# Routing weights of the first expert layer by DMA from DRAM in place of a spreading matmul, and another top-two in the second router

### Which function is being tuned?

```python
# block one: rw (4096, 64) holds 8 routing weights per token, zero elsewhere
expert_out = jax.vmap(lambda gw_, uw_, dw_: _mlp(x, gw_, uw_, dw_))(Wg, Wu, Wd)   # silu(x@gw.T) * (x@uw.T) @ dw.T
out = jnp.einsum('eth,te->th', expert_out, rw) + _mlp(x, Sg, Su, Sd)
# block two
probs = jax.nn.softmax(x @ router_w + router_b, axis=-1)       # 9 columns
top_v, top_i = jax.lax.top_k(probs, 2)
gates = jnp.sum(jax.nn.one_hot(top_i, 9) * top_v[..., None], axis=-2)
```

### What was edited?

Layer one's weights are no longer cut into three bf16 parts. They are transposed in fp32, kept in SBUF and written to a DRAM tensor `rw_fm` of 64 rows by 4096 tokens. For each tile and chunk SyncE then copies, for every expert that owns rows of the tile, that expert's 512 numbers from DRAM to each of its rows in SBUF (four slots of 128 x 512 fp32). VectorE multiplies the up result by that into PSUM, and then by the silu. In block two's router the ranks by comparing all pairs are replaced by `max` and `match_replace`.

```diff
@@ route0
-            pe.wait_ge(cut, 1)
-            pe.wait_ge(T["ffn0_loaded"], 16 * FFN0_LOADS)
-            def turn(c, k):
...
-                        mm = pe.matmul(ps[0:PARTS * EHALF, 2 + 2 * (k % 2) + g, t * P:(t + 1) * P],
-                                       parts[:, ds(CT * c + t, 1), g, :, :].rearrange("p o i e -> p (o i e)"), T["ident_bf"][:],
-                                       start=True, stop=True)
...
+            for c in range(CHUNKS):
+                pe.wait_ge(weighted, 1 + c // (CHUNKS // 2))
+                if c >= 4:
+                    pe.wait_ge(tr_kept[c % 2], c // 2 - 1)
+                for t in range(CT):
+                    mm = pe.transpose(ps[0:EXPERTS, 2 + c % 4, t * P:(t + 1) * P], w1[:, (CT * c + t) * EXPERTS:(CT * c + t + 1) * EXPERTS],
+                                      T["ident"][:])
+                mm.then_inc(tr_done, 1)
...
+            for c in range(CHUNKS):
+                sp.wait_ge(tr_kept[c % 2], c // 2 + 1)
+                sp.dma_start(cols(T["rw_dram"], c), cols(rw_fm, c)[0:EXPERTS]).then_inc(rw_out, 16)
+            sp.wait_ge(rw_out, 16 * CHUNKS)
@@ experts, SyncE
+def owners(j):
+    rows = range(P * j, P * (j + 1))
+    return [(max(HIDDEN * e, rows[0]) - rows[0], min(HIDDEN * (e + 1), rows[-1] + 1) - rows[0], e)
+            for e in range(rows[0] // HIDDEN, rows[-1] // HIDDEN + 1)]
...
+            def load_rb(c, j):
+                if j >= ROUTED_TILES:
+                    return
+                if c > 0 or j >= RB_SLOTS:
+                    sp.wait_ge(gu_done, ROUTED_TILES * c + j - RB_SLOTS + 1)
+                s = j % RB_SLOTS
+                for first, last, e in owners(j):
+                    sp.dma_start(rb[first:last, s, :], T["rw_dram"][e:e + 1, c * CHUNK:(c + 1) * CHUNK].broadcast_to([last - first, CHUNK]))\
+                        .then_inc(rb_in[s], 16)
             for j in range(HT):
                 sp.wait_ge(wl_done, j + 1)
                 sp.dma_start(split[j], w_slots[slot_of(j)].bitcast(F32)).then_inc(split_out[slot_of(j)], 16)
+                load_rb(0, j)
...
                     sp.wait_ge(ur_done, HT * c + j - 3)
                     sp.dma_start(w_slots[slot_of(j)].bitcast(F32), split[j]).then_inc(split_in[slot_of(j)], 16)
+                    load_rb(c, j)
@@ experts, TensorE
                 mm = three(ps[0:r, UB[j % 2], :], w_slot(j, 0, 1), w_slot(j, 1, 1), h_hi[:], h_lo[:])
-                if j < ROUTED_TILES:
-                    mm = pe.matmul(ps[:, RB[j % 2], :], sel[0:PARTS * EHALF, j % HALF_TILES, :],
-                                   rw[0:PARTS * EHALF, j // HALF_TILES, ds(c * CHUNK, CHUNK)], start=True, stop=True)
                 mm.then_inc(ur_done, 1)
@@ experts, VectorE, router of block two
-                s.done(v.tensor_tensor(pairs(above), pa, pb, ALU.is_gt), False)
-                s.done(v.tensor_tensor(pairs(equal), pa, pb, ALU.is_equal))
...
-                s.done(v.tensor_tensor(above, above, equal, ALU.add))
-                s.done(v.tensor_reduce(rank[:].rearrange("p t e -> p (t e)"), above.rearrange("p (g e) -> p g e", e=E1), AX.X, ALU.add))
...
+                for t in range(CT):
+                    s.done(v.max(top[:, t, :], pr[:, t, :]), t == CT - 1)
...
+                s.done(v.memset(top[:, :, TOP1:8], UNMATCHED))
+                v.sem_inc(router_turn, 1)
+                for t in range(CT):
+                    s.done(v.match_replace(out=w1[:, t, :], in_to_replace=top[:, t, :], in_values=pr[:, t, :],
+                                           imm_value=TAKEN), t == CT - 1)
@@ experts, VectorE, a tile of layer one
-                    dve.wait_ge(silu_done, g + 1)
                     dve.wait_ge(ur_done, g + 1)
-                    product = gu[0:r, j % 2, :] if j < ROUTED_TILES else hm[0:r, slot(j), :]
-                    ins = v.tensor_tensor(product, ps[0:r, UB[j % 2], :], act_g[0:r, j % 2, :], ALU.mult)
                     if j < ROUTED_TILES:
-                        ins.then_inc(gu_done, 1)
+                        s = j % RB_SLOTS
+                        dve.wait_ge(rb_in[s], 16 * rb_loads(s, ROUTED_TILES) * c + 16 * rb_loads(s, j + 1))
+                        v.tensor_tensor(ps[:, RB[j % 2], :], ps[0:r, UB[j % 2], :], rb[:, s, :], ALU.mult).then_inc(gu_done, 1)
+                        dve.wait_ge(silu_done, g + 1)
                         dve.wait_ge(gu_done, ROUTED_TILES * c + j + 1)
-                        v.tensor_tensor(hm[:, slot(j), :], ps[:, RB[j % 2], :], gu[:, j % 2, :], ALU.mult).then_inc(hm_done, 1)
+                        v.tensor_tensor(hm[:, slot(j), :], ps[:, RB[j % 2], :], act_g[:, j % 2, :], ALU.mult).then_inc(hm_done, 1)
```

More of the change, by code:

```diff
@@ L798, in route0 @@
         den, rden = sb("r0_den", [P, TILES]), sb("r0_rden", [P, TILES])
-        parts = sb("r0_parts", [P, TILES, 2, PARTS, EHALF], BF16)
+        rw_fm = T["rw"][:].rearrange("p a t -> p (a t)").bitcast(F32)
         gate_w, gate_b = sb("r0_gw", [P, EXPERTS]), sb("r0_gb", [P, EXPERTS])
@@ L807, in route0 @@
         step = sem("r0_step")
-        cut = sem("r0_cut")
         weighted = sem("r0_weighted")
-        upper_cut = sem("r0_upper_cut")
-        rest_ready = sem("r0_rest_ready")
         tr_done = sem("r0_tr_done")
         tr_kept = [sem(f"r0_tr_kept{g}") for g in range(2)]
+        rw_out = sem("r0_rw_out")
         block = ctx.enter_context(nc.Block())
@@ L843, in _ @@
             routed = ROUTED_TILES * D
-            sp.dma_start(T["sel"][0:PARTS * EHALF], A["sel"]).then_inc(T["ffn0_loaded"], 16)
             sp.dma_start(T["w_d"][:, 0:routed], A["wd"]).then_inc(T["ffn0_loaded"], 16)
             sp.dma_start(T["w_d"][0:SHARED_ROWS, routed:HT * D], A["sd"]).then_inc(T["ffn0_loaded"], 16)
+            for c in range(CHUNKS):
+                sp.wait_ge(tr_kept[c % 2], c // 2 + 1)
+                sp.dma_start(cols(T["rw_dram"], c), cols(rw_fm, c)[0:EXPERTS]).then_inc(rw_out, 16)
+            sp.wait_ge(rw_out, 16 * CHUNKS)
         over = lambda u: slice(u * TILES * EXPERTS // 2, (u + 1) * TILES * EXPERTS // 2)
-        half = lambda t, u: t[:, over(u)].rearrange("p (t e) -> p t e", e=EHALF)
-        part = lambda i, u: parts[:, u * TILES // 2:(u + 1) * TILES // 2, :, i, :].rearrange("p t g e -> p (t g) e")
         @block.tensor
@@ L874, in _ @@
             run(pe, step_)
-            pe.wait_ge(cut, 1)
-            pe.wait_ge(T["ffn0_loaded"], 16 * FFN0_LOADS)
-            def turn(c, k):
[L880 to L884, removed]
-                        mm = pe.matmul(ps[0:PARTS * EHALF, 2 + 2 * (k % 2) + g, t * P:(t + 1) * P],
-                                       parts[:, ds(CT * c + t, 1), g, :, :].rearrange("p o i e -> p (o i e)"), T["ident_bf"][:],
-                                       start=True, stop=True)
-                mm.then_inc(tr_done, 1)
[L890 to L895, removed]
+            for c in range(CHUNKS):
[5 more added lines that the diff above has]
+                                      T["ident"][:])
+                mm.then_inc(tr_done, 1)
         @block.scalar
@@ L917, in _ @@
                 nc.scalar.activation(lg[:, over(u)], lg[:, over(u)], ACT.Sigmoid).then_inc(scored, 1)
[L919 to L926, removed]
-                act.wait_ge(tr_done, c + 1)
[L928 to L933, removed]
+            for c in range(0, CHUNKS, 2):
+                act.wait_ge(tr_done, c + 1)
+                nc.scalar.activation(cols(rw_fm, c)[0:EXPERTS], ps[0:EXPERTS, 2 + c % 4, :], ACT.Copy).then_inc(tr_kept[0], 1)
         @block.vector
@@ L998, in _ @@
                     .then_inc(weighted, 1)
[L1000 to L1011, removed]
-                dve.wait_ge(tr_done, c + 1)
[L1013 to L1018, removed]
+            for c in range(1, CHUNKS, 2):
+                dve.wait_ge(tr_done, c + 1)
+                v.tensor_copy(cols(rw_fm, c)[0:EXPERTS], ps[0:EXPERTS, 2 + c % 4, :]).then_inc(tr_kept[1], 1)
 ROUTED_TILES = EXPERTS * HIDDEN // P
@@ L1041 @@
 TOP1 = 2
-EARLY_LOADS = ("wqkv", "wo", "wr", "b_r1", "less9", "sel1")
-FFN0_LOADS = len(EARLY_LOADS) + 5
-ROUTER_STEPS = 16
+EARLY_LOADS = ("wqkv", "wo", "wr", "b_r1", "sel1")
+FFN0_LOADS = len(EARLY_LOADS) + 4
+ROUTER_STEPS = 20
 WG, WU, WD = 0, HIDDEN_ALL, 2 * HIDDEN_ALL
@@ L1053, with rb_loads @@
 W_SLOTS = 5
+RB_SLOTS = 4
+def owners(j):
+    rows = range(P * j, P * (j + 1))
+    return [(max(HIDDEN * e, rows[0]) - rows[0], min(HIDDEN * (e + 1), rows[-1] + 1) - rows[0], e)
+            for e in range(rows[0] // HIDDEN, rows[-1] // HIDDEN + 1)]
+def rb_loads(slot, j):
+    return sum(len(owners(i)) for i in range(j) if i % RB_SLOTS == slot)
 def slot_of(j):
@@ L1104, in experts @@
     wqkv, wo, wr = (T[k] for k in ("wqkv", "wo", "wr"))
-    sel = T["sel"]
     with ExitStack() as ctx:
@@ L1138, in experts @@
         pr, w0, w1 = (sb(f"e_{n}", [P, CT, E1]) for n in ("pr", "w0", "w1"))
-        rank = w1
-        above = nt[:].rearrange("p t d -> p (t d)")[:, 0:CT * E1 * E1]
```

(51 more changed lines are left out.)

### What did one profiled run look like?

How to read it: one execution, slowest core, us unless ns; L and a number is a source line. 1 busy time by engine, 2 the same in 40 slices (tenths; PEclk the granted TensorE clock), 3 DMA queues, 4 the chain that set the end, 5 groups by cost and what they waited for, 6 DMA issues and landing times. The chain is left out here.

```text
span 2075.9 us, 25471 instructions
## 1 busy us (share of the span) xinstructions
PE 1825.3 (88%) x7668; PEld 1083.9 (52%) x7668; DVE 1454.5 (70%) x2624; ACT 812.9 (39%) x1501; POOL 682.3 (33%) x610
## 2 busy tenths in 40 slices
PE   2888888851899999989899899998997998999999
PEld 1455455541566656556556465565564554555555
DVE  5776666548666686986968969869689577554444
ACT  1466565631433324324233243332432543443333
POOL 2011111100000491943737718447376076000000
PEclk9988887855799999999999999999998998999999
DMA  7544343010223353323333233333331000000000
GB/s 262 153 115 108 102 116 94 26 70 0 77 106 115 99 175 99 97 78 96 86 87 96 76 96 87 87 96 85 87 97 31 1 5 6 6 6 5 5 5 5
DMA packets 101223, 157.84 MB, mean 76 GB/s; under 512 B 11221, under 2 KB 49454, under 8 KB 97929
## 3 DMA queue, kind: packets, MB, share of 16 engines
q1 hardware_dynamic: 97495, 154.65, 25.3%
q10 hardware_dynamic: 1586, 1.30, 0.2%
q0 software_dynamic: 2048, 0.79, 0.2%
HBM read 123.27 MB, written 33.42 MB: 75 GB/s over the span
## 5 line engine op out<-in xcount | busy, mean ns | idle before, releaser
L1293 PE MATMUL psum<-e_hhi,e_ring 128*128 128x512 f32 x704 | 480.6, 683 | 40.9 <-DVE e_hm L1736 32.0
L1548 ACT ACTIVATE e_gu<-psum 128x512 f32<-128x512 f32 (+1 forms) x368 | 219.0, 597 | 668.1 <-PE psum L1295 527.4
L1302 PE MATMUL psum<-e_hm,w_d 128*128 128x512 f32 (+1 forms) x736 | 383.9, 604 | 14.8 <-DVE e_x L1665 12.2
L1732 DVE TENSOR_TENSOR e_gu<-psum,e_gu 128x512 f32<-128x512 f32 x352 | 241.3, 686 | 185.4 <-PE psum L1332 170.3
L1800 POOL TENSOR_TENSOR e_prod<-e_state,e_phi 128x512 f32<-128x512 f32 x256 | 356.2, 1430 | 5.5 <-DVE e_y L1605 3.2
L1768 DVE TENSOR_TENSOR e_hm<-psum,e_gu 128x512 f32<-128x512 f32 x256 | 175.3, 689 | 206.0 <-ACT e_gu L1573 154.3
L1294 PE MATMUL psum<-e_hhi,e_ring 128*128 128x512 f32 x704 | 282.6, 401 | 0.0
L1295 PE MATMUL psum<-e_hlo,e_ring 128*128 128x512 f32 x704 | 281.7, 400 | 0.0
L1412 PE MATMUL psum<-e_hm,w_gu 128*128 128x512 f32 x512 | 266.8, 607 | 8.6 <-DVE e_hm L1768 3.5
L1573 ACT ACTIVATE e_gu<-psum 128x512 f32<-128x512 f32 x256 | 152.4, 597 | 287.1 <-PE psum L1295 260.8
L1736 DVE TENSOR_TENSOR e_hm<-psum,e_gu 128x512 f32<-128x512 f32 x352 | 243.6, 692 | 12.1
(11 more groups left out here) (238 smaller groups left out, 2482.9 us busy)
## 6 DMA issues: line engine op xcount, KB each, us to landing
e_ring<-w_split SPq DMA_DIRECT2D x308, 256.0 KB, 2.6
qk_parts<-at_part SPq DMA_DIRECT2D x96, 192.0 KB, 2.7
w_split<-e_ring SPq DMA_DIRECT2D x44, 256.0 KB, 2.0
at_qs<-qk_parts SPq DMA_DIRECT2D x16, 576.0 KB
at_ks<-qk_parts SPq DMA_DIRECT2D x16, 576.0 KB
w_gu<-in_w SPq DMA_DIRECT2D x2, 2048.0 KB, 10.6
sel_buf_r<-w_split SPq DMA_DIRECT2D x14, 256.0 KB, 2.6
w_gu<-in_wg SPq DMA_DIRECT2D x1, 2904.0 KB
```

The source lines that it names most:

```text
L1293: pe.matmul(out, w_hi, x_hi, start=first, stop=False)
L1302: mm = pe.matmul(ps[:, ACC, :], weights_at(T, WD + P * j, P)[0:rows(j), :], hm[0:rows(j), slot(j), :], start=(j == 0), stop=(j == HT - 1))
L1548: a(act_g[0:r, j % 2, :], ps[0:r, GB[j % 2], :], ACT.Silu).then_inc(silu_done, 1)
L1732: ins = v.tensor_tensor(product, ps[0:r, UB[j % 2], :], act_g[0:r, j % 2, :], ALU.mult)
```

### What were the times without the change?

| | |
|---|---|
| time, median of 3 runs | 2077.13 us (2068.6 to 2082.84) |
| the profiled execution's own time | 2077.66 us |
| its span | 2075.9 us |
| mean granted TensorE clock | 0.926 of full |
| busy: TensorE, VectorE, ScalarE, GpSimd | 1825.3, 1454.5, 812.9, 682.3 us |
| layer one's router | 431 to 532 us of the span |
| 560 to 580 us (first chunk of the experts): TensorE busy, matmuls, VectorE busy, clock, DMA | 20.00 us, 74, 13.71 us, 1.00, 0.28 at 106 GB/s |
| 800 to 900 us: TensorE, VectorE, GpSimd busy, clock | 94.28, 80.62, 58.89 us, 0.97 |
| 1000 to 1100 us: the same | 90.63, 78.45, 47.84 us, 0.95 |
| 1100 to 1200 us: the same | 90.51, 88.70, 73.20 us, 0.95 |
| reads of split weights, 308 of 256 KB | 2.6 us from issue to landing |

### What did the forecast say?

TensorE was taken to set the pace in layer one's expert tiles, with VectorE nearly full and GpSimd's recurrence keeping its length. Sum: 2077 - 83 - 20 - 4 + 32 = 2002 us, range 1960 to 2065.

### Faster or slower?

Change in run time: -3.8%.

The changed kernel takes 1996.42 us in the median of four runs (1991.62 to 2005.14), against 2078.98 us before (four runs). The ratio is 0.9615, 95% interval 0.9563 to 0.9667: about 80 us less. The profiled execution took 2000.29 us, its span is 1998.5 us, the mean granted clock of TensorE 0.936 (0.926 before).

What follows compares the result with a forecast made beforehand.

Steps and rivals of the forecast that it cites:

- the exchange of the matmul: Layer one's expert tiles: dropping 352 spreading matmuls of 0.235 us each gives -83 us if TensorE stays the limit.
- the router: Block two's ranking on VectorE: some 5.5 us less per chunk, part of it holding TensorE up; -20 us.
- the tail: End of layer one's router: loses the three-part split, gains fp32 transposes and a trip through DRAM; -4 us.
- the limit of 1.95 us for SyncE's requests: Layer one's tiles: SyncE's 3.4 requests with their waits must fit under 1.95 us a tile.
- the give-back: Layer one's chunks: GpSimd's slots begin to hold VectorE, so a third of the gain, 32 us, is given back.
- The traffic: Copies add 256 KB per tile on the reload queue; DMA is busy 28% at 106 GB/s, so doubling fits.
- The way to slower: SyncE's requests take 2.5 us a tile, every tile waits for weights or routing rows: about 2150 us; slower 0.14.

### Why was the prediction right, and where its sum was not?

Forecast were 2002 us, 1960 to 2065; 1996.42 us were measured. The time was right, and it was put together from three terms that were all off and cancelled: the exchange of the matmul brought less than forecast, the router and the tail more. That the sum came within 6 us is luck in that part.

**The main cause of the measured outcome.** Two edits, about equal and nearly independent, give the 80 us: the spreading matmul is gone from the tiles where TensorE set the pace (tiles 4 to 28 of the eight chunks, 510.9 to 472.9 us), and the short ranking in block two took 4.2 us out of a burst on VectorE for which TensorE stood. The kernel before with nothing but the short router in block two took 2033.56 us, ratio 0.9815. The changed kernel with the long router put back took 2037.73 us, ratio 0.9826. Their product, 0.9644, lies within the interval of the whole change, 0.9563 to 0.9667.

**The router was mis-sized.** The prediction gave it 20 us: 5.5 us of VectorE's time in each of eight chunks, about half of it hidden. Alone it is worth 1.85%, 38 us: nothing of it was hidden. Of the five passes over 324 elements, three took 1.44 to 1.55 us beside GpSimd's products and 0.50 us in the last chunk, without them; the other two took 0.49 us, so the 1.5 us were not the price of all five, and the burst on VectorE shrank by 4.2 us (5.8 to 1.7 us), not by 5.5. The three stand in a row between two tiles, TensorE's buffers hold two tiles, so TensorE stood and its granted clock fell to 0.79 over those four tiles. The stretch took 16.3 us before and 12.1 us with the short router, with or without the spreading matmul: the whole 4.2 us. In six chunks that is 25 of the 30.4 us by which layer one's chunks got shorter in the trace (the other two routers stand in layer two, which got 4.7 us shorter); how the other 5 us come about was not tested.

**TensorE's saving was over-sized, and so was what is left of it.** Of "-83 us if TensorE stays the limit", 51 us were to be left once 32 us were given back. With the old router in place, the exchange took 30.2 us from layer one's eight chunks. The step that failed is that TensorE sets the pace of all of layer one's tiles. It does so from tile 4 to tile 28: in the chunks looked at it never stands there, a plain tile fell from 2.50 to 2.25 us, and the stretches of all eight chunks together from 510.9 to 472.9 us, 38 us of the 45 that 192 matmuls of 0.235 us are. From tile 28 to 36 VectorE is busy 99% of the time in the later chunks, and there the missing matmuls gave nothing (170.0 us before, 171.2 us after). From tile 36 to the next chunk's tile 4 TensorE stands at times in either kernel, and there the exchange, with the long router in place, cost some time (326.6 us before, 333.2 us with it, over seven such stretches). In the first chunk, which has nothing of block two beside it, 8.4 of 10.3 us came (116.4 to 108.0 us). The new order of VectorE's multiplies, the up result first and the silu after it, was not run alone; where TensorE never stands it has nothing to give, elsewhere its share is open. The working also counted the tile of that chunk wrong: a down matmul in fp32 has two records, so 290 records in 80 us are 32 tiles of nine records, 2.5 us each, not 2.16. No term of the sum rests on that, but the limit of 1.95 us for SyncE's requests does; it was in fact 2.25 us.

**The reason given for the give-back was half right.** The prediction let GpSimd's own length hold VectorE at the places where VectorE takes over its products. Such waits did not grow: 11.7 us before, 7.9 us after for the sums of y, from 700 to 1500 us. GpSimd is in the way all the same. With a quarter of its products the kernel took 1962.06 us, and the state's addition on VectorE fell from 2.89 to 2.33 us: it lengthens VectorE's instructions that read two tensors from SBUF. With VectorE's sums cut in half and GpSimd's work whole, it took 1968.18 us. Neither of the two did much for tiles 4 to 28 (472.9 us in the changed kernel, 471.1 and 470.7 us); both shortened the seven stretches from tile 28 to the next chunk's tile 4 (458.8 us, 427.8 and 431.1 us). So VectorE sets the pace there, and GpSimd through it; which of them would be worth more after the other is cut stays open.

**The tail was under-sized.** 4 us were forecast; from the scaling of the weights to the first tile took 20.7 us before and 13.5 us after, where four passes on ScalarE and six on VectorE over 1024 elements went, and 32 transposes of 6.6 us came.

**The traffic was judged rightly for the total.** The forecast was that twice the bytes fit. From 540 to 620 us, in the first chunk, VectorE waits for copies 21 times, 17.8 us in all, and TensorE is still busy 78.84 of 80 us. With the copies left out after the first chunk the kernel took 1996.83 us, so they cost nothing that four runs can tell; in the traces layer one's chunks are 12.8 us shorter without them, so a cost of up to some 10 us isn't excluded. The way to slower, requests that take 2.5 us a tile, did not come: in a stretch of the sixth chunk SyncE issued two or three copies in 0.8 to 1.4 us and a reload in 0.34 to 0.42 us, below 2.25 us for a tile. Nor would 2.5 us a tile have made 2150 us by itself: that is what TensorE's plain tiles took in the kernel before.

### What carries over to other kernels?

A share of busy time read in the first chunk isn't that of the chunks in stride: cut one chunk in stride into stretches between two marks of the same kind, and ask in each who has slack; work taken from one engine pays only in the stretches where the others have some. Put the marks on the engine whose work goes: between marks on another one, the gain shows up a few tiles too late, since the buffers let the first run ahead. A short burst on an engine that is nearly full costs its whole length when the buffers on either side hold only two tiles, and the granted clock falls with it. And before an instruction is priced by its size, look for the same instruction at a time when the neighbouring engine rests.

### What did the runs show of the hardware?

- VectorE's passes with both inputs in SBUF took 1.44 to 1.55 us beside GpSimd and 0.49 to 0.50 us without it (128x324 fp32); the 128x2048 addition 2.89 and 2.33 us on average. Sums over 128x1024 elements, with one SBUF input, took 1.21 us in both.
- A bf16 matmul of 512 columns, placed behind an fp32 matmul and ahead of a group into the same PSUM bank, raised a tile from 2.25 to 2.76 us; the bf16 matmul of the kernel before, behind a group and in a bank of its own, made it 2.50 us. Whether the order or the bank does it was not tried.
- Writing a product to PSUM cost VectorE 693 ns, writing it to SBUF 686 ns.
- Twice the traffic on one queue moved the landing of a 256 KB reload from 2.6 to 3.8 us, and with the copies left out after the first chunk it was 2.6 us again.
- Nearly the same code ahead of the experts took from 502.0 to 519.7 us in eight profiled executions of kernels that hardly differ there, close to half of what either edit is worth: stages are to be compared from a mark of their own.
